# Gelu expert stage: up products in four PSUM banks, every fourth unit rounded and split on VectorE, and own programs on the engines

**Profiler page.** One profiled execution on the slowest core, in us unless ns is written; L12 is line 12 of the kernel. 1 busy time (PEld: TensorE's weight loads), 2 busy tenths in 40 slices (PEclk: granted clock), 3 DMA queues, 4 the chain that ended last, 5 costly groups with the idle time before them and its releaser, 6 DMA issues. The chain is left out here.

```text
span 723.9 us, 10666 instructions
## 1 busy us (share of the span) xinstructions
PE 651.0 (90%) x3324; PEld 489.7 (68%) x3324; DVE 477.3 (66%) x810; ACT 425.4 (59%) x804; POOL 352.6 (49%) x328
## 2 busy tenths in 40 slices
PE   7899999999999945979888778899999799999996
PEld 5577766678878634657555456688778577787784
DVE  4999982688787726013635463977877538778876
ACT  2697533666666624964677534666566636666663
POOL 5000052158777731022477613377777630877784
PEclk9999999999999976987899799999999999999999
DMA  2400021200000020011400034000000040000001
GB/s 41 74 2 1 1 49 26 45 1 0 1 0 1 1 29 8 19 29 42 75 0 0 1 73 74 1 0 1 1 0 1 0 73 1 0 1 0 1 1 29
DMA packets 33645, 12.78 MB, mean 18 GB/s; under 512 B 18041, under 2 KB 33537, under 8 KB 33601
## 3 DMA queue, kind: packets, MB, share of 16 engines
q1 hardware_dynamic: 32721, 11.42, 8.8%
q10 hardware_dynamic: 880, 0.79, 0.5%
HBM read 9.65 MB, written 0.52 MB: 14 GB/s over the span
## 5 line engine op out<-in xcount | busy, mean ns | idle before, releaser
L604 POOL TENSOR_TENSOR hid_lo<-area,hid_hi 128x512 fp32r<-128x512 f32 x216 | 274.8, 1294 | 127.8 <-ACT hid_hi L569 127.7
L562 ACT ACTIVATE area<-ps 128x512 f32<-128x512 f32 x192 | 104.3, 596 | 105.3 <-PE ps L443 105.3
L722 DVE TENSOR_TENSOR area<-ps,area 128x512 f32<-128x512 f32 x224 | 144.3, 686 | 32.3 <-PE ps L456 30.0
L710 DVE TENSOR_TENSOR area<-ps,area 128x512 f32<-128x512 f32 x192 | 123.7, 686 | 55.7 <-PE ps L443 55.6
L569 ACT ACTIVATE hid_hi<-area 128x512 fp32r<-128x512 f32 x224 | 129.7, 632 | 7.7 <-DVE area L722 7.7
L443 PE MATMUL ps<-x,w_lo 128*128 128x512 f32 x416 | 133.9, 404 | 0.0
L440 PE MATMUL ps<-x,w_hi 128*128 128x512 f32 x416 | 133.6, 403 | 0.2 <-DVE x L639 0.2
L473 PE MATMUL ps<-hid_hi,dn 128*128 128x512 f32 x224 | 94.0, 419 | 12.0 <-POOL hid_lo L604 10.8
L408 POOL TENSOR_TENSOR w_lo<-raw_up,w_hi 128x1024 fp32r<-128x1024 f32 x13 | 35.1, 2717 | 132.9 <-ACT dn L400 132.9
L443 PEld LDWEIGHTS ps<-x,w_lo 128*128 128x128 f32 x416 | 80.2, 193 | 19.3
L440 PEld LDWEIGHTS ps<-x,w_hi 128*128 128x128 f32 x416 | 79.2, 191 | 19.1 <-ACT area L559 0.5
(11 more groups left out here) (313 smaller groups left out, 834.8 us busy)
## 6 DMA issues: line engine op xcount, KB each, us to landing
raw_up<-in_L_ffn_w SPq DMA_DIRECT2D x24, 256.0 KB, 4.9
raw_dn<-in_L_ffn_w SPq DMA_DIRECT2D x6, 256.0 KB, 5.8
raw_up<-in_L_ffn_W SPq DMA_DIRECT2D x2, 256.0 KB, 4.3
out<-X SPq DMA_DIRECT2D x2, 256.0 KB, 3.1
area<-area SPq DMA_DIRECT2D x1, 508.0 KB
area<-area SPq DMA_DIRECT2D x1, 448.0 KB
X<-in_x ACTq DMA_DIRECT2D x1, 256.0 KB, 4.0
X<-in_x SPq DMA_DIRECT2D x1, 256.0 KB, 4.9
```

Of the source, the lines that this page charges most:

```text
L562: nc.scalar.activation(act_s[:, c % 2, :], ps[:, c % 2, :], ACT.Silu).then_inc(S("act_done"), 1)
L604: nc.gpsimd.tensor_tensor(hid_lo[:, c % NB, :], hid[:, c % NB, :], hid_hi[:, c % NB, :].bitcast(F32), ALU.subtract).then_inc(S("hid_lo"), 1)
L710: nc.vector.tensor_tensor(gated[:, c % NB, :], ps[:, 2 + c % 2, :], act_s[:, c % 2, :], ALU.mult)\
L722: nc.vector.tensor_tensor(hid[:, c % NB, :], ps[:, 4 + c % 2, :], gated[:, c % NB, :], ALU.mult)\
```

**Timings so far.**

| what | value |
|---|---|
| time, median of 3 runs | 722.02 us (721.91 to 728.59) |
| the profiled execution: its own time, its span | 725.66 us, 723.9 us |
| mean granted TensorE clock of that execution | 0.943 of full speed |
| TensorE matmul busy over the span | 651.0 us (90%) |
| VectorE, ScalarE, GpSimd busy over the span | 477.3, 425.4, 352.6 us |
| first and last Gelu activation of the stage | start at 350.1 and at 400.5 us |
| six-microsecond stretch 386 to 392: busy PE, DVE, ACT, POOL | 5.00, 2.58, 4.23, 4.83 us |
| granted clock in that stretch | 1.00 |

**Task.**

```python
def _L1_ffn_ref(x, gate_w, gate_b, W1, b1, W2, b2):
    ...
    def step(acc, params):
        w1, bb1, w2, bb2, we = params
        h = jax.nn.gelu(xf @ w1 + bb1, approximate=False)
        y = h @ w2 + bb2
        return (acc + we[:, None] * y, None)
    out, _ = jax.lax.scan(step, jnp.zeros_like(xf), (W1, b1, W2, b2, cw.T))
    return out.reshape(Bb, Tt, Dd)
```

**Patch.** The up products of the Gelu stage take PSUM banks 0 to 3, two pairs in turn. TensorE's order becomes: spread of p, up products of p+1, down products of p-2. For units 3, 7, 11 and so on (the slot `OWN`), VectorE writes the weighted product twice, once rounded as `hid_hi` and once in full as `hid`, and later does the subtraction to `hid_lo`; ScalarE and GpSimd leave these units out. Each engine gets a program for this stage that is written out unit by unit, where VectorE and GpSimd had loops. The semaphores of rounding and subtraction are split by who does the work, and the Silu stages count theirs without the Gelu stage's units.

```diff
--- before.py
+++ after.py
@@ -444,9 +444,23 @@
                                      start=False, stop=True).then_inc(S("h2_done") if k else S("h1_done"), 1)
 
             def products(p):
-                product(p, 0)
-                if not gelu:
+                if gelu:
+                    gelu_product(p)
+                else:
+                    product(p, 0)
                     product(p, 1)
+
+            def gelu_product(p):
+
+                bank = 2 * (p % 2)
+                cols = [slice(half * HALF + p // E * CH, half * HALF + (p // E + 1) * CH) for half in range(2)]
+                for half in range(2):
+                    if p >= 2:
+                        pe.wait_ge(S("act_done"), base + 2 * p + half - 3)
+                    nc.tensor.matmul(ps[:, bank + half, :], w_hi[:, p % E, 0, :], x2[:, cols[half]], start=True, stop=False)
+                for half in range(2):
+                    nc.tensor.matmul(ps[:, bank + half, :], w_lo[:, p % E, 0, :], x2[:, cols[half]],
+                                     start=False, stop=True).then_inc(S("h1_done"), 1)
 
             def spread(p):
 
@@ -468,7 +482,12 @@
                         rows = slice(32 * q, 32 * q + 32)
                         nc.tensor.matmul(ps[:, 6 + half, :], b2hl[rows].rearrange("p a c -> p (a c)"), dispT[rows, :],
                                          start=True, stop=False, tile_position=(rows.start, 0))
-                    pe.wait_ge(S("hid_lo"), base + u + 1)
+                    if not gelu:
+                        pe.wait_ge(S("hid_lo"), GBASE[l] + u + 1)
+                    elif u % NB == OWN:
+                        pe.wait_ge(S("own_lo"), u // NB + 1)
+                    else:
+                        pe.wait_ge(S("gelu_lo"), OWN * (u // NB) + u % NB + 1)
                     for part in (hid_hi, hid_lo):
                         mm = nc.tensor.matmul(ps[:, 6 + half, :], dn[:, e], part[:, u % NB, :],
                                               start=(e == 0 and part is hid_hi and not gelu),
@@ -511,6 +530,18 @@
                 pe.wait_ge(S("w2_placed"), 1)
             if l == 2:
                 pe.wait_ge(S("wb_hi"), 1)
+            if gelu:
+                products(1)
+                for p in range(pairs + PLAG):
+                    if p < pairs:
+                        spread(p)
+                    if p == E - 2:
+                        pe.wait_ge(S("x2_lo"), 4 * l + 4)
+                    if 1 <= p < pairs - 1:
+                        products(p + 1)
+                    if p >= PLAG:
+                        down(p - PLAG)
+                return
             spread(0)
             for p in range(1, pairs + PLAG):
                 if p == E:
...
@@ -581,24 +608,109 @@
...
+                    pair(at, c)
             for c in range(2):
                 round_hidden(U, c - 2)
 
+        OWN = NB - 1
+
+        def gelu_scalar(act):
+
+            l, base, U = GELU_LAYER, UBASE[GELU_LAYER], UNITS[GELU_LAYER]
+
+            def activate(u):
+
+                act.wait_ge(S("h1_done"), base + u + 1)
+                if u >= NB:
+                    act.wait_ge(S("hid_done"), base + u - NB + 1)
+                e = u // 2 % EXPERTS[l]
+                nc.scalar.activation(gated[:, u % NB, :], ps[:, u % 4, :], ACT.Gelu, bias=b1T[:, e:e + 1]).then_inc(S("act_done"), 1)
+
+            def round_hidden(u):
+
+                if u % NB == OWN:
+                    return
+                act.wait_ge(S("hid_done"), base + u + 1)
+                if u >= NB:
+                    act.wait_ge(S("w3_done"), base + u - NB + 1)
+                nc.scalar.activation(hid_hi[:, u % NB, :], hid[:, u % NB, :], ACT.Copy).then_inc(S("gelu_hi"), 1)
+
+            activate(0)
+            activate(1)
+            act.wait_ge(S("disp_turned"), l + 1)
+            nc.scalar.activation(dispT[:], ps[:, 4, :], ACT.Copy).then_inc(S("dispT_done"), 1)
+            for u in range(2, U, 2):
+                activate(u)
+                activate(u + 1)
+                round_hidden(u - 2)
+                round_hidden(u - 1)
+            round_hidden(U - 2)
+
+        def gelu_gpsimd(pool):
+
+            base, U = UBASE[GELU_LAYER], UNITS[GELU_LAYER]
+            for u in range(U - 2):
+                if u % NB == OWN:
+                    continue
+                pool.wait_ge(S("gelu_hi"), OWN * (u // NB) + u % NB + 1)
+                if u >= NB:
+                    pool.wait_ge(S("w3_done"), base + u - NB + 1)
+                nc.gpsimd.tensor_tensor(hid_lo[:, u % NB, :], hid[:, u % NB, :],
+                                        hid_hi[:, u % NB, :].bitcast(F32), ALU.subtract).then_inc(S("gelu_lo"), 1)
+
+        def gelu_vector(dve, residual):
+
+            base, U = UBASE[GELU_LAYER], UNITS[GELU_LAYER]
+
+            def weigh(u):
+
+                slot, spread = u % NB, ps[:, 4 + u % 2, :]
+                dve.wait_ge(S("db_done"), base + u + 1)
+                dve.wait_ge(S("act_done"), base + u + 1)
+                if slot == OWN:
+                    if u >= NB:
+                        dve.wait_ge(S("w3_done"), base + u - NB + 1)
+                        dve.wait_ge(S("own_lo"), u // NB)
+                    nc.vector.tensor_tensor(hid_hi[:, slot, :], spread, gated[:, slot, :], ALU.mult).then_inc(S("own_hi"), 1)
+                elif u >= NB:
+                    dve.wait_ge(S("gelu_lo"), OWN * (u // NB - 1) + slot + 1)
+                nc.vector.tensor_tensor(hid[:, slot, :], spread, gated[:, slot, :], ALU.mult).then_inc(S("hid_done"), 1)
+
+            def own_low(u):
+
+                dve.wait_ge(S("hid_done"), base + u + 1)
+                dve.wait_ge(S("own_hi"), u // NB + 1)
+                if u >= NB:
+                    dve.wait_ge(S("w3_done"), base + u - NB + 1)
+                nc.vector.tensor_tensor(hid_lo[:, OWN, :], hid[:, OWN, :], hid_hi[:, OWN, :].bitcast(F32), ALU.subtract)\
+                    .then_inc(S("own_lo"), 1)
+
+            for u in range(U):
+                if u == U // 2 + LAG - 2:
+                    residual(0)
+                weigh(u)
+                if u % NB == 0 and u:
+                    own_low(u - 1)
+            own_low(U - 1)
+            u = U - 2
+            dve.wait_ge(S("gelu_hi"), OWN * (u // NB) + u % NB + 1)
+            dve.wait_ge(S("gelu_lo"), OWN * (u // NB) + u % NB)
+            dve.wait_ge(S("w3_done"), base + u - NB + 1)
+            nc.vector.tensor_tensor(hid_lo[:, u % NB, :], hid[:, u % NB, :], hid_hi[:, u % NB, :].bitcast(F32), ALU.subtract)\
+                .then_inc(S("gelu_lo"), 1)
+            residual(1)
...
+
         def ffn_gpsimd(pool, l):
 
+            if l == GELU_LAYER:
+                gelu_gpsimd(pool)
+                return
             base, U = UBASE[l], UNITS[l]
 
             def low(at, c, first):
-                pool.wait_ge(S("hid_hi"), at + (base + c + 1))
+                pool.wait_ge(S("hid_hi"), at + (GBASE[l] + c + 1))
                 if not (first and c < NB):
                     pool.wait_ge(S("w3_done"), at + (base + c - NB + 1))
                 nc.gpsimd.tensor_tensor(hid_lo[:, c % NB, :], hid[:, c % NB, :],
```

More of the change, by code:

```diff
@@ L547, in ffn_scalar @@
                 binary_place(act)
+            if gelu:
+                gelu_scalar(act)
+                return
             def activate(at, c):
                 act.wait_ge(S("h1_done"), at + (base + c + 1))
[L552 to L555, removed]
+                if not (isinstance(at, int) and at + c < 2):
                     act.wait_ge(S("gated"), at + (GBASE[l] + c - 1))
[L557 to L562, removed]
+                nc.scalar.activation(act_s[:, c % 2, :], ps[:, c % 2, :], ACT.Silu).then_inc(S("act_done"), 1)
             def round_hidden(at, c):
@@ L583, in ffn_scalar @@
                 pair(0, c)
[L584 to L592, removed]
+            with nc.scalar.Fori(BODY, U, BODY) as at:
+                for c in range(0, BODY, 2):
+                    pair(at, c)
             for c in range(2):
@@ L715, in weigh @@
                 dve.wait_ge(S("db_done"), at + (base + c + 1))
[L716 to L719, removed]
+                dve.wait_ge(S("gated"), at + (GBASE[l] + c + 1))
                 if not (isinstance(at, int) and at + c < NB):
-                    dve.wait_ge(S("hid_lo"), at + (base + c - NB + 1))
+                    dve.wait_ge(S("hid_lo"), at + (GBASE[l] + c - NB + 1))
                 nc.vector.tensor_tensor(hid[:, c % NB, :], ps[:, 4 + c % 2, :], gated[:, c % NB, :], ALU.mult)\
@@ L735, in residual @@
                         .then_inc(S("x_updated"), 1)
+            if gelu:
+                gelu_vector(dve, residual)
+                return
             def pair(at, c, sums=False):
-                if not gelu:
-                    for half in range(2):
-                        gate(at, c + half)
+                for half in range(2):
+                    gate(at, c + half)
                 if sums:
@@ L759, in ffn_vector @@
```

(4 more changed lines are left out.)

**After the run.** Slower: a run takes 1.1% more time than it did.

The kernel after the change takes 732.28 us (median of 15 runs, 729.24 to 735.10) against 723.93 us before (15 runs on the same chips). The ratio is 1.0106, with a 95% interval of 1.0086 to 1.0125: 8.35 us slower, where 720 us, and at most 723, had been forecast.

A forecast was written before the change was run, and what follows sets the result against it. TensorE's matmuls (2.3 us a pair) plus its 1.3 us stand every second pair were taken to set the pace. Gains of 2.9 (pairs) and 2 (start), less 2.7 (residual) and 0.4 (tail), gave 2 us off: 720 us, range 715 to 723.

The forecast's parts named there:

- The loop of waits before the change: Gelu stage before: down product to GpSimd's subtractions set 3.2 us a pair; the new order cuts this to about 2.1.
- The new wait in every second pair: Gelu stage: VectorE's rounded product awaits the late down product, then two multiplications; TensorE stands some 1.3 us every second pair.
- The steady pairs: Twelve pairs of the Gelu stage: 2.95 us each, 0.24 less than before, 2.9 us gained in all.
- The residual's additions: Middle of the Gelu stage: four additions between late down product and next weighing, 0.68 us each, give back about 2.7 us.
- The start: Start of the Gelu stage: up products run ahead, gaining some 2 us.
- The tail: End of the Gelu stage: loses perhaps 0.4 us.
- The sum: All terms of the Gelu stage together: 2 us off the kernel's time.
- The way to the slower side: Gelu stage: added VectorE work and late down product stretch two pairs past 6.4 to 6.8 us; kernel about 726 us.

**Why the prediction was wrong.**

**The main cause of the 8.35 us.** In the new order TensorE issues the down products behind the next up products, and VectorE's work that has to wait for them stands directly ahead of TensorE's next spread. Where this meets the residual's four additions in the middle of the stage, TensorE stands idle for 3.20 us, and then its granted clock falls from 1.00 to 0.50 (from 2.4 to 1.2 GHz) for some 10 us. The stretch of four pairs around it takes 20.86 us instead of 13.38: 7.48 of the stage's 8.21 us. Moving these four additions one pair later, and nothing else, makes the stage 6.1 us and the kernel 4.7 us shorter (727.56 us). Filling the gap with twelve useless matmuls keeps the clock at 1.00 and shortens the stage by 4.5 us; its whole time, 730.34 us, is too near 732.28 to show this. Making the down products ahead of the up products instead shortens the gap to 2.27 us only, and the clock falls all the same. So the cause is where the four additions stand: before the change they ran while TensorE had a spread, up products and down products to do, and the spread that needs the weighing behind them did not wait.

**Why nothing pays for it.** VectorE's own rounded product, in every fourth unit, waits for the same late down product, and its two multiplications make TensorE stand 1.57 us in every second pair. With these units given back to ScalarE and GpSimd, and all else of the change kept, a pair takes 2.32 instead of 3.11 us and the kernel 721.46 us, 10.8 us less (the stage 57.79 us, 8.9 less), although the gap and the low clock in the middle are still there. So the relief of ScalarE and GpSimd cost much and bought nothing: their loop of waits had already been cut by the new order. In a stage much longer than these 16 pairs this might change: GpSimd then subtracts without a pause, and its seven subtractions in 8.82 us are 2.52 us a pair, an estimate of the pace that it would set.

Point by point:

- *The loop of waits before the change* (down product, spread, up products, Gelu, rounding, subtraction: 3.2 us a pair) was read rightly, and so was that the new order takes it off the path: without own units TensorE alone sets the pace, 2.32 us where 2.3 had been worked out.
- *The new wait in every second pair* was foreseen, but mis-sized: 1.3 us forecast, 1.57 measured, so 3.11 us a pair instead of 2.95. The steady pairs gained 0.1 us each and not 0.24: 0.70 us over the eight pairs measured apart from the middle. The forecast had 2.9 us for twelve pairs. From the last down matmul's start to VectorE's first multiplication it is 0.59 us, to the second 0.61 more, and to the spread another 0.73: 1.93 us, where the forecast had 0.4 of latency and two times 0.65.
- *The residual's additions* were said to give back about 2.7 us. As a delay that is right: the spread behind the gap comes 2.8 us later than the steady rhythm has it (6.87 us from the 10th spread to the second half of the 11th, against 4.03 for the same step two pairs earlier). This is the step that failed: a gap was priced by its length alone. The fall of the clock behind it was left out, 4.3 us by the kernel with the gap filled (7.49 against 11.79 us for the two pairs behind it).
- *The start* was to gain 2 us as up products run ahead. It lost 0.7, although TensorE has one pair of down products less to make before its 4th spread. The stage begins at the half clock either way, and the clock came back at about 357.4 us before and about 360 us after: before the change the first down products already ran at full speed, after it the third up products still ran at half. That this is the whole reason was not tested; in the four other traces with this order of TensorE's at the start, the clock came back 9.8 to 10.9 us behind the transposes of the routing weights, against 6.6 before the change.
- *The tail* was to lose 0.4 us and lost 0.7. The new order cost more there than this shows: before the change the granted clock was 0.50 between 406 and 408 us, inside the tail, and after it the tail ran at 1.00.
- *The sum.* The stage was to become 1.8 us shorter and became 8.2 us longer. Of these 10.0 us of miss, 4.3 are the low clock behind the gap, 2.7 the start, 2.5 the pairs (0.70 us gained in eight, and in the middle's four 0.3 lost once the gap and the clock are taken off, against 2.9 gained), 0.3 the tail and 0.1 the additions' delay.
- *The way to the slower side* that was named, VectorE's work stretching two pairs to 6.8 us, did not happen: they take 6.22. What made the kernel slower was for the larger part the clock, of which the prediction said nothing. It had been at 1.00 in the steady part of the stage before the change, but there TensorE's matmuls never waited longer than 0.8 us.

The Trainium skill's page "TensorE: Matmul & The Clock Gate", section "HAM oscillation — how this bites in real kernels", describes this trap: a TensorE that waits too long between groups of matmuls falls back to half rate and runs the next group cold. The traces here show the same: idle stretches of 3.20, 3.17 and 2.27 us were followed by a granted clock of 0.50, while 1.31 us of idle in every second pair (the stand of 1.57 us as the profile counts it) was not. They differ in the size: the bound that the section sets for an idle gap is above all three, and the measurement decides.

What stays open: the whole times moved less than the stage did. In three of the kernels (the gap filled, with and without own units, and the additions one pair later) the unchanged part ahead of the stage took 352.6 to 353.3 us in the profiled execution, against 349.9 to 351.6 in the four others. The difference arises in the first 22 us of the execution and stays: one and the same ScalarE instruction starts at 21.1 to 21.7 us in these three, and at 18.3 to 19.0 us before the change, after it and with the down products first; and sixteen small matmuls of the first layer norm take 3.41 us instead of 1.90. The kernel without own units alone begins as slowly (21.3 us) and has won back half of that by 45 us. The code there is the same in all; why some executions begin more slowly was not tested. Nor was a kernel run without own units and with the additions one pair later, or one with the four PSUM banks alone.

**To carry to other kernels.**

When work is deferred in an in-order queue, list what other engines do between its completion and the next instruction of that queue that waits for them; that sum is a stand in every round, and one-off work (a residual, a flush) adds to it where it meets it. Price an idle gap of TensorE by its length and by the matmuls behind it at half clock, above all where a one-off of several microseconds on another engine stands between two groups of matmuls; give TensorE independent work there. Before a helper engine takes a share, ask whether the engine to be relieved still sets the pace once the order is changed.

**What the runs showed of the hardware.**

- The low clock behind a gap lasted about 10 us in all three kernels that had it (to about 397.8, 393.2 and 398.1 us), although TensorE was busy nearly without a pause in it: 6.00 of 6.00 us between 392 and 398 after the change, at a granted 0.51.
- Where in the gap the clock falls differs. In the kernel after the change the first matmul behind the gap, at 386.84, still took 0.50 us, the next, at 388.03, 0.79. Without own units it fell inside a gap of the same length (granted clock 0.75 over 380 to 386, the gap ending at 383.93).
- A single long stand is not needed for a fall. Before the change, at the stage's end, the granted clock was 0.50 between 406 and 408 us, and the longest idle of TensorE ahead of it was 0.78 us (403.09), with others of 0.50 and 0.51 us close to it (401.11 and 404.33). After the change waits of 0.70, 0.51 and 0.42 us at the same place (410.48, 411.72 and 412.87) left it at 1.00 up to 417. No run here says what decides between the two.
- When the half clock at the start of the stage ends differs by 10 us between kernels whose work up to the stage is the same: at about 357.4 us before, 360 after, 362.5 without own units, 367.4 with the down products first. A change that saves fractions of a microsecond a pair can win or lose more than its whole gain there.
